# A decoder layer on one core: the attention mask's fill tile made by GpSimd instead of ScalarE

## The chip, the cores and the metric

The kernel runs on one core of a Trainium2 chip. The metric is the device time of one launch in microseconds (us). The times of the kernel before come from three runs; the trace comes from one further, profiled execution of it. The engines are named as in the trace: PE (TensorE; PEld is its weight load), ACT (ScalarE), DVE (VectorE), POOL (GpSimd) and SP (SyncE, which here only issues DMAs). They run side by side, each through its own instructions in program order, and meet at semaphores.

## The reference, cut to what matters

Four sequences of 512 rows with 256 columns go through one layer: a gated convolution, cross attention with a mask, and a mixture of experts. The change lies in the attention, of which this is the core:

```
scores = jnp.einsum('nqd,nkd->nqk', Q, Kp) / jnp.sqrt(jnp.float32(DQ))
scores = jnp.where(mask, jnp.float32(-1000000000.0), scores)
w = jax.nn.softmax(scores, axis=2)
y = jnp.einsum('nqk,nkd->nqd', w, V)
...
x = x + _L0_xattn_ref(_layernorm(x, axis=-1), ctx_1024, ctx_1024, mask_BxSxS2_bk1, ...)
x = x + _L0_ffn_ref(_layernorm(x, axis=-1), ...)
```

The mask is a byte for each of 4 x 512 x 512 scores. The kernel takes it as a number to be added: a byte of 1 becomes -1e30 (MASKED), a byte of 0 becomes 0.

## The kernel before, in words

All of the order is written out by hand: one instruction stream for each engine, with counting semaphores between them.

**First stage.** For each of the four sequences t, PE turns the normalised rows and multiplies by W_in, DVE runs the recurrence, PE multiplies by W_out, ACT takes a tanh, and POOL adds the result to x (L387) and makes the second norm's reciprocal root as a power of -0.5 (`root`, L380). Keys and values of the next sequence, and queries of the one before, are made in between. The queries of the last sequence are made after the stage, inside the attention's opening: DVE normalises the rows (`query_norm`, L631), PE turns them (`query_turn`, L935), ACT and DVE copy them (L443 and L662), and PE multiplies by W_q (`query`).

**Attention.** There are 16 tiles g of 128 query rows (NT = 16). SP loads the mask of tile g, 128 x 512 bytes, into one of two halves of `mask_tile` (`stage`, L302). ACT turns it into numbers in one of two halves of `mask_fill` (`fill`, L481). PE makes the scores in a PSUM bank (`scores`). DVE adds `mask_fill` and takes the row maximum (`softmax_front`, L712), ACT takes the exponential (`exp`, L485), PE turns the probabilities (L1019), ACT copies them (`probs_copy`, L490), PE multiplies by the values (`pv`). DVE then adds the residual, takes the third norm's moments (L618 to L626), POOL makes the root for this one tile (L380, form 128x1) and DVE writes the normalised rows (`normalised`, L631 twice). PE turns these (`row_turn`, L1031), ACT copies them twice (`row_copy`, L496 and L497) and PE makes the router's logits (`route`).

PE's order for tile g (`attend`) is: turn the probabilities of g, scores of g+2, route of g-2, pv of g, turn the rows of g-1. ACT's order in the middle of the stage is: `probs_copy(g)`, `exp(g+1)`, `row_copy(g-1)`, `fill(g+3)`. Between `fill(2, 0)`, the fill of tile 4, and `row_copy(0)` ACT also makes the shared expert's high parts (`sh_high`, L515), once. POOL's whole work in this stage is one `root` for each tile, in a loop.

The semaphores that matter: `s_mt` (a mask tile has landed), `s_fill` (a fill is made; SP's `stage(g)` waits for g-1 of them before it loads over the bytes, DVE waits for g+1 of them), `s_sc` (the scores of a tile are made), `s_top` (DVE has read a fill and has the row maximum), `s_rs1` and `s_rs2` (POOL's roots). All matmuls are recorded under the helper's line L928 or, for transposes, L935, L1019, L1031.

**After the attention.** The shared expert, the routing, and 39 slots of expert work follow. They take the rest of the span and hold none of the changed instructions. SP loads the later experts' weights when the last `pv` is done.

Of the kernel before, what the change touches and what calls it, by code (L numbers as in the profile page):

```python
# [9 lines left out]
ALU = mybir.AluOpType  # L10
ACT = mybir.ActivationFunctionType
# [8 lines left out]
NT = B * QT  # L20
# [15 lines left out]
MASKED = -1e30  # L36
# [4 lines left out]
def decoder_layer(nc, a, out):  # L41
    ctx = ExitStack()
    with ctx:
# [3 lines left out]
        def sem(name):  # L47
            return ctx.enter_context(nc.semaphore(name))
# [26 lines left out]
        with ExitStack() as before_high:  # L75
# [6 lines left out]
            with ExitStack() as raw:  # L82
                def sb_raw(name, shape, dt=F32):
                    return raw.enter_context(nc.sbuf_tensor(name, shape, dt))

                qT_featT = [sb_raw(f"qT_featT{t}", [P, DC, S]) for t in range(B - 1)]
                mask_tile = sb_raw("mask_tile", [P, 2, S], U8)
# [71 lines left out]
        with nc.sbuf_tensor("mask_fill", [P, 2, S], F32) as mask_fill:  # L159
# [53 lines left out]
        s_mt = [sem(f"mask_tile_staged{i}") for i in range(2)]  # L213
        s_kept = sem("rows_kept")
        s_sc, s_fill, s_top, s_ntop, s_exp = (
            sem(n) for n in ("scores", "mask_fill_made", "row_top", "row_neg_top", "probs_made"))
# [139 lines left out]
        @block.gpsimd  # L356
        def _(pool):

            nc.gpsimd.memset(ident[:, :], 0.0).then_inc(s_const, 1)
            nc.gpsimd.memset(before[:, :], 1.0).then_inc(s_const, 1)  # L360
            nc.gpsimd.memset(pad_row[:, :], 0.0).then_inc(s_const, 1)
            pool.wait_ge(s_const, 3)
            nc.gpsimd.iota(pad_row[:, D:D + 1].bitcast(I32), pattern=[[0, 1]], base=B * S,
                           channel_multiplier=1).then_inc(s_zero, 2)
            nc.gpsimd.affine_select(out=ident[:, :], in_=ident[:, :], compare_op=ALU.not_equal, fill=1.0, base=0,
                                    pattern=[[-1, P]], channel_multiplier=1).then_inc(s_id, 1)
            nc.gpsimd.affine_select(out=before[:, :], in_=before[:, :], compare_op=ALU.is_gt, fill=0.0, base=0,
                                    pattern=[[1, P]], channel_multiplier=-1).then_inc(s_before, 1)
            nc.gpsimd.memset(ones[:, :], 1.0).then_inc(s_const, 1)
            for e in range(E):  # L370
                nc.gpsimd.memset(order[:, :, e:e + 1], float(E - e)).then_inc(s_const, 1)
            nc.gpsimd.iota(tile_start[:, :, :], pattern=[[P, SLOT_TILES], [0, E]], base=0, channel_multiplier=0,
                           allow_small_or_imprecise_dtypes=True).then_inc(s_const, 1)

            nc.gpsimd.memset(minus_half[:, :], -0.5).then_inc(s_mhalf, 1)
            pool.wait_ge(s_mhalf, 1)

            def root(rs, mv, m, s_ve, s_rs, n):
                pool.wait_ge(s_ve, n + 1)
                nc.gpsimd.tensor_tensor(rs[:, 0:m], mv[:, :, 1], minus_half[:, 0:m], ALU.pow).then_inc(s_rs, 1)  # L380

            def first_stage(t, more):
                if more:
                    root(rs0, mv0, QT, s_ve0, s_rs0, t + 1)
                for half in range(2):
                    pool.wait_ge(s_th, 2 * t + half + 1)
                    nc.gpsimd.tensor_tensor(x[:, bass.ds(t * QT + 2 * half, 2), :], th[:, half],  # L387
                                            x[:, bass.ds(t * QT + 2 * half, 2), :], ALU.add).then_inc(s_x1, 1)
                root(rs1, mv1, QT, s_ve1, s_rs1, t)

            root(rs0, mv0, QT, s_ve0, s_rs0, 0)
            for t in range(B - 1):
                first_stage(t, True)
            first_stage(B - 1, False)

            root(rs2, mv2, 1, s_ve2, s_rs2, 0)

            nc.gpsimd.iota(rows[:, :, D].bitcast(I32), pattern=[[P, NT]], base=0,
                           channel_multiplier=1).then_inc(s_number, 1)
            with pool.Fori(1, NT) as g:  # L400
                root(rs2, mv2, 1, s_ve2, s_rs2, g)

            pool.wait_ge(s_zeroed, 16)
            pool.wait_ge(s_slot, 1)
            pool.wait_ge(s_number, 1)
            pool.wait_ge(s_kept, NT)
            for k in range(TOP_K):
                for half in range(2):
                    pool.wait_ge(s_wcol, 2 * k + half + 1)
                    for n in range(half * NT // 2, (half + 1) * NT // 2):  # L410
                        nc.gpsimd.indirect_dma_start(  # L411
                            out=slot_in, out_offset=bass.IndirectOffsetOnAxis(ap=slot[:, k, n:n + 1], axis=0),
                            in_=rows[:, n, :], in_offset=None).then_inc(s_sent[k][half], 16)


            for s_ in s_begun:
                pool.wait_ge(s_, 16)
            def add(i, r):
                pool.wait_ge(s_ey, i + 3)
                nc.gpsimd.indirect_dma_start(  # L420
                    out=sums, out_offset=bass.IndirectOffsetOnAxis(ap=slot_row[r][:, D:D + 1].bitcast(I32), axis=0),
                    in_=ex_y[:, r % 2, :], in_offset=None, compute_op=ALU.add).then_inc(s_added, 16)

            for i in range(SLOT_TILES):
                if i >= 1:
                    pool.wait_ge(s_added, 16 * i)
                add(i, i % RING)

        @block.scalar
        def _(act):  # L430
# [10 lines left out]
            def query_copies(t, at=0):  # L441
                act.wait_ge(s_x1T, 2 * t + 1)
                nc.scalar.activation(xn1T[:, 0, :], bank[at][:, :], ACT.Copy).then_inc(s_x1Ta, 1)  # L443

            def query_bias(t, at=4):
                for c in range(DC):
                    act.wait_ge(s_qp, 2 * t + c + 1)
                    nc.scalar.activation(qT_featT[t][:, c, :], bank[at + c][:, :], ACT.Identity,
                                         bias=bias_q[:, c:c + 1]).then_inc(s_q, 1)
# [25 lines left out]
            for t in range(1, B):  # L475
                first_stage(t, True)

            def fill(pair, par):

                act.wait_ge(s_mt[par], 16 * pair + 16)  # L480
                nc.scalar.activation(mask_fill[:, par, :], mask_tile[:, par, :], ACT.Copy, scale=MASKED).then_inc(s_fill, 1)  # L481

            def exp(g, par):
                act.wait_ge(s_ntop, g + 1)
                nc.scalar.activation(prob[:, par, :], bank[par][:, :], ACT.Exp, bias=neg_top[:, par:par + 1],  # L485
                                     scale=SCALE, accum_out=row_sum[:, par:par + 1]).then_inc(s_exp, 1)

            def probs_copy(g, par):
                act.wait_ge(s_pT, g + 1)
                nc.scalar.activation(probT[:, par], bank[2 + par][:, :].rearrange("p (a b) -> p a b", a=QT),  # L490
                                     ACT.Copy).then_inc(s_pTc, 1)

            def row_copy(g):
                act.wait_ge(s_rT, g + 1)
                turned = bank[6][:, 0:D].rearrange("p (c n) -> p c n", c=DC)
                nc.scalar.activation(rowT, turned, ACT.Copy).then_inc(s_rTc, 1)  # L496
                nc.scalar.activation(qT_featT[g // QT][:, :, g % QT * P:(g % QT + 1) * P], turned,  # L497
                                     ACT.Copy).then_inc(s_feat, 1)

            fill(0, 0)  # L500
            fill(0, 1)
            query_copies(B - 1, at=2)
            exp(0, 0)
            query_bias(B - 1, at=6)
            fill(1, 0)
            probs_copy(0, 0)
            exp(1, 1)
            fill(1, 1)
            probs_copy(1, 1)
            exp(2, 0)  # L510
            fill(2, 0)

            act.wait_ge(s_shw, 16 * 3)
            for i in range(2):
# [6 lines left out]
            for g in range(2, NT - 2):  # L521
                probs_copy(g, g % 2)
                exp(g + 1, (g + 1) % 2)
                row_copy(g - 1)
                if g + 3 < NT:
                    fill((g + 3) // 2, (g + 3) % 2)
            probs_copy(NT - 2, 0)
            exp(NT - 1, 1)
            act.wait_ge(s_feat, QT)
# [702 lines left out]
```

## Time and profile before

| what | value |
|---|---|
| median of three runs | 478.75 us |
| lowest and highest of them | 478.7 and 483.5 us |
| the profiled execution's own time | 481.08 us |
| its span, from the first to the last instruction | 479.3 us |
| mean granted PE clock in the span | 0.971 of full speed |
| busy shares of the span | PE 91%, PEld 71%, DVE 45%, ACT 32%, POOL 27% |

The span and all times in the trace are those of the one profiled execution. It was 2.33 us longer than the median of the runs, and 1.78 us of it lie outside the span. A time in the rows further down is counted from the span's start. The busy shares are means over stages that differ: the attention, from about 93 to 172 us, has to be read for itself.

### The profile page before, as it was taken

How to read it: one execution, taken by the hardware profiler on the slowest of the kernel's cores; microseconds unless marked ns; L12 is line 12 of the kernel's file. 1: busy time of each engine (PE TensorE's matmuls, PEld its weight loads, DVE VectorE, ACT ScalarE, POOL GpSimd, SP SyncE). 2: the span in 40 equal slices, each digit the busy share in tenths (PEclk: the TensorE clock that was granted, in tenths of full speed). 3: DMA queues.
4: the chain of work that ended last, by engine and by line, in shares of the span. 5: the costliest groups of instructions: out<-in, count | busy, mean ns of one | idle time of the engine just before them, and what ended most of it. 6: DMA issues, size and time to landing. Idle time of an engine off the chain costs nothing.

```text
span 479.3 us, 6470 instructions
## 1 busy us (share of the span) xinstructions
PE 438.5 (91%) x1978; PEld 338.1 (71%) x1979; DVE 216.1 (45%) x519; ACT 155.5 (32%) x294; POOL 130.7 (27%) x125
## 2 busy tenths in 40 slices
PE   4979999899999987999996999999999999999970
PEld 1554665557777776778774888888888888888850
DVE  2644646538766758364463443323323323322320
ACT  1322233356554553234250242222222222222210
POOL 2121211201111100787700133223223223223320
PEclk9997999999999998999997999999999999999995
DMA  7999012000000054314377132333323323333225
GB/s 237 395 314 282 29 65 98 12 11 13 16 12 16 2 174 176 134 67 144 122 230 253 12 52 49 55 48 52 55 46 54 53 46 55 49 50 55 25 31 186
DMA packets 37460, 45.23 MB, mean 94 GB/s; under 512 B 3360, under 2 KB 30752, under 8 KB 37408
## 3 DMA queue, kind: packets, MB, share of 16 engines
q1 hardware_dynamic: 29440, 35.34, 23.0%
q0 software_dynamic: 7152, 9.34, 12.1%
q10 hardware_dynamic: 848, 0.28, 0.4%
q8 instruction: 12, 0.20, 0.2%
q14 instruction: 8, 0.07, 0.1%
HBM read 28.24 MB, written 18.82 MB: 98 GB/s over the span
## 4 chain that ended last, share of the span: by engine, by line
PE 68%; issue 17%; DVE 7%; ACT 3%; DMA 1%; POOL 1%; POOLq 1%; SPq 0%; DVEq 0%
PE bank L928 57%; PE bank L1082 4%; PE bank L1153 4%; PE bank L1132 2%; DMA early<-in_ctxT 1%; DVE ew_rest L864 1%; DVE feat_rest L762 1%; PE bank L935 1%; ACT ew_high L548 1%; DVE work L783 1%; DVE st L618 1%; DVE work L666 1%; ACT L538 1%; POOL rs L380 1%; POOL x L387 1%
## 5 line engine op out<-in xcount | busy, mean ns | idle before, releaser
L420 POOL DMA_INDIRECT sums<-work x39 | 62.0, 1589 | 166.1 <-ACT work L582 163.6
L928 PE MATMUL bank<-ew_down,work 128*128 x312 | 73.8, 379 | 0.9 <-DVE work L902 0.9
L902 DVE COPY work<-bank 128x512 f32<-128x512 f32 x39 | 27.0, 691 | 103.5 <-PE bank L1153 103.5
L928 PE MATMUL bank<-ew_high,row_high 128*128 x156 | 72.5, 465 | 0.4 <-issue 0.4
L928 PEld LDWEIGHTS bank<-ew_down,work 128*128 128x128 f32 x312 | 59.0, 189 | 10.6 <-issue 1.1
L928 PE MATMUL bank<-ew_high,row_rest 128*128 x156 | 62.3, 400 | 0.0
L928 PE MATMUL bank<-ew_rest,row_high 128*128 x156 | 62.1, 398 | 0.0
L582 ACT ACTIVATE work<-bank,work 128x256 f32<-128x256 f32 x39 | 18.5, 474 | 115.8 <-PE bank L928 103.8
L380 POOL TENSOR_TENSOR rs<-mv,minus_half 128x1 f32<-128x1 f32 (+1 forms) x24 | 16.8, 701 | 114.3 <-DVE mv L626 114.3
L411 POOL DMA_INDIRECT slot_in<-rows_all,slot x32 | 39.0, 1218 | 27.1 <-DVE rows_all L848 17.6
L928 PE MATMUL bank<-work,early 128*128 128x512 f32 x64 | 31.9, 646 | 6.2 <-DVE work L666 5.2
L898 DVE TENSOR_TENSOR work<-work,bank 128x512 f32<-128x512 f32 x39 | 26.8, 687 | 21.5 <-PE bank L928 21.5
L575 ACT ACTIVATE work<-bank 128x512 f32<-128x512 f32 x39 | 23.3, 598 | 35.0 <-PE bank L928 35.0
L928 PEld LDWEIGHTS bank<-ew_high,row_rest 128*128 128x128 f32 x156 | 29.7, 190 | 6.9
L928 PEld LDWEIGHTS bank<-ew_high,row_high 128*128 128x128 f32 x156 | 29.9, 192 | 5.4 <-issue 0.8
L928 PEld LDWEIGHTS bank<-ew_rest,row_high 128*128 128x128 f32 x156 | 29.9, 192 | 4.7
L928 PE MATMUL bank<-ew_gu,work 128*128 128x256 f32 x128 | 31.5, 389 | 0.4 <-ACT work L490 0.2
L1082 PE MATMUL bank<-sh_down,work 128*128 128x256 f32 x128 | 29.9, 385 | 1.5 <-DVE x L788 1.4
L928 PE MATMUL bank<-ew_gu,qT_featT 128*128 128x512 f32 x64 | 29.9, 593 | 0.0
L1082 PEld LDWEIGHTS bank<-sh_down,work 128*128 128x128 f32 x128 | 23.7, 190 | 7.1 <-DVE x L788 3.1
L928 PE MATMUL bank<-feat_high,sh_high 128*128 128x512 f32 x64 | 27.1, 424 | 1.2 <-DVE work L783 1.0
L928 PEld LDWEIGHTS bank<-work,early 128*128 128x128 f32 x64 | 12.8, 207 | 20.5 <-issue 17.2
(129 smaller groups left out, 647.5 us busy)
## 6 DMA issues: line engine op xcount, KB each, us to landing
slot_in<-pad_row SPq DMA_DIRECT2D x1, 5031.0 KB, 27.2
work<-slot_in SPq DMA_DIRECT2D x39, 129.0 KB, 2.1
ew_gu<-in_gate_w SPq DMA_DIRECT2D x8, 512.0 KB, 7.2
ew_gu<-in_up_w SPq DMA_DIRECT2D x8, 512.0 KB, 8.9
ew_down<-in_down_w SPq DMA_DIRECT2D x8, 512.0 KB, 6.9
x<-in_x SPq DMA_DIRECT2D x4, 512.0 KB, 8.4
sums<-x SPq DMA_DIRECT2D x4, 512.0 KB, 3.0
ctx_late<-in_ctxT SPq DMA_DIRECT2D x3, 512.0 KB, 8.9
```

Of the source, the lines that this page charges most:

```text
L380: nc.gpsimd.tensor_tensor(rs[:, 0:m], mv[:, :, 1], minus_half[:, 0:m], ALU.pow).then_inc(s_rs, 1)
L387: nc.gpsimd.tensor_tensor(x[:, bass.ds(t * QT + 2 * half, 2), :], th[:, half], x[:, bass.ds(t * QT + 2 * half, 2), :], ALU.add).then_inc(s ...
L411: nc.gpsimd.indirect_dma_start(out=slot_in, out_offset=bass.IndirectOffsetOnAxis(ap=slot[:, k, n:n + 1], axis=0), in_=rows[:, n, :], in_of ...
L420: nc.gpsimd.indirect_dma_start(out=sums, out_offset=bass.IndirectOffsetOnAxis(ap=slot_row[r][:, D:D + 1].bitcast(I32), axis=0), in_=ex_y[: ...
L575: nc.scalar.activation(ex_act[:, par, :], bank[1 + par][:, :], ACT.Silu).then_inc(s_eact, 1)
L582: nc.scalar.activation(ex_y[:, par, :], bank[6 + par][:, 0:D], ACT.Copy, scale=slot_row[r][:, D + 1:D + 2]).then_inc(s_ey, 1)
L898: tt(ex_hid[:, par, :], ex_act[:, par, :], bank[3 + par][:, :], ALU.mult).then_inc(s_ehid, 1)
L902: nc.vector.tensor_copy(ex_hidT, bank[5][:, :].rearrange("p (a b) -> p a b", a=IC)).then_inc(s_ehTc, 1)
L928: ins = mm(dst, lhsT, rhs, start=(n == 0), stop=(n == len(pairs) - 1))
L1082: ins = mm(bank[6 + q % 2][:, 0:D], cols(sh_hid, i, q), sh_down[:, i, :], start=(i == 0), stop=(i == IC - 1))
L1132: ins = nc.tensor.transpose(bank[0][:, c * P:(c + 1) * P], slot_row[r][:, c * P:(c + 1) * P], ident[:, :])
L1153: ins = nc.tensor.transpose(bank[5][:, c * P:(c + 1) * P], ex_hid[:, par, c * P:(c + 1) * P], ident[:, :])
```

## The change

ACT's sixteen fills go. POOL makes them, with a multiplication of the mask bytes by MASKED. Three of them stand ahead of the first root of the attention (and behind the last root of the first stage, in program order), the fourth behind that root, and then one behind each further root, three tiles ahead. A fill of tile 2 or later first waits until DVE has read the fill two tiles back. POOL's loop over the roots is written out, since the instructions now differ.

```diff
             first_stage(B - 1, False)
 
+            def fill(g):
+                if g >= 2:
+                    pool.wait_ge(s_top, g - 1)
+                pool.wait_ge(s_mt[g % 2], 16 * (g // 2) + 16)
+                nc.gpsimd.tensor_scalar(mask_fill[:, g % 2, :], mask_tile[:, g % 2, :], MASKED, None,
+                                        ALU.mult).then_inc(s_fill, 1)
+
+            fill(0)
+            fill(1)
+            fill(2)
             root(rs2, mv2, 1, s_ve2, s_rs2, 0)
+            fill(3)
 
             nc.gpsimd.iota(rows[:, :, D].bitcast(I32), pattern=[[P, NT]], base=0,
                            channel_multiplier=1).then_inc(s_number, 1)
-            with pool.Fori(1, NT) as g:
+            for g in range(1, NT):
                 root(rs2, mv2, 1, s_ve2, s_rs2, g)
+                if g + 3 < NT:
+                    fill(g + 3)
...
-            def fill(pair, par):
-
-                act.wait_ge(s_mt[par], 16 * pair + 16)
-                nc.scalar.activation(mask_fill[:, par, :], mask_tile[:, par, :], ACT.Copy, scale=MASKED).then_inc(s_fill, 1)
...
-            fill(0, 0)
-            fill(0, 1)
             query_copies(B - 1, at=2)
             exp(0, 0)
             query_bias(B - 1, at=6)
-            fill(1, 0)
             probs_copy(0, 0)
             exp(1, 1)
-            fill(1, 1)
             probs_copy(1, 1)
             exp(2, 0)
-            fill(2, 0)
...
                 row_copy(g - 1)
-                if g + 3 < NT:
-                    fill((g + 3) // 2, (g + 3) % 2)
```

## Rows read from the trace of the kernel before

**Rows 1.** Engines' busy time in one tile's stretch: length, then PE, PEld, DVE, ACT, POOL, clock

```profile
139.30:143.85 4.55, 4.55 (x23) 3.33 (x22) 3.06 (x12) 2.44 (x6) 0.55 (x2) 1.00 0.05 14
```

**Rows 2.** Timeline of the same tile: start, duration, engine, line, operation, [idle before]

```profile
138.08 0.63 ACT L481 ACTIVATE mask_fill<-mask_tile 128x512 f32<-128x512 uint8 x1
138.60 0.60 ACT L490 ACTIVATE work<-bank 128x512 f32<-128x512 f32 x1
...
139.05 0.54 POOL L380 TENSOR_TENSOR rs<-mv,minus_half 128x1 f32<-128x1 f32 x1 [4.01 <-DVE mv L626]
...
139.85 1.97 PE L928 MATMUL bank<-ew_gu,work 128*128 128x256 f32 x8
...
143.55 0.69 DVE L712 CUSTOM_DVE_ANT_0 bank<-bank,mask_fill 128x512 f32<-128x512 f32 x1
```

**Rows 3.** Timeline of the attention's opening, 91 to 99 us

```profile
91.60 3.60 PE L928 MATMUL bank<-ew_gu,qT_featT 128*128 128x512 f32 x8
92.39 1.14 ACT L481 ACTIVATE mask_fill<-mask_tile 128x512 f32<-128x512 uint8 x2
...
93.20 1.02 POOL L380 TENSOR_TENSOR rs<-mv,minus_half 128x4 f32<-128x4 f32 x1 [2.13 <-DVE mv L626]
93.62 0.70 DVE L712 CUSTOM_DVE_ANT_0 bank<-bank,mask_fill 128x512 f32<-128x512 f32 x1 [0.50 <-ACT mask_fill L481]
...
94.49 1.37 DVE L631 TENSOR_SCALAR work<-x,mv,rs 128x256 f32<-128x256 f32 x4
96.00 1.06 PE L935 MATMUL bank<-ident,work 128*128 128x128 f32 x8 [0.81 <-DVE work L631]
...
98.05 3.67 PE L928 MATMUL bank<-work,early 128*128 128x512 f32 x8 [0.99 <-DVE work L662]
```

**Rows 4.** Timeline of ACT in the third tile, 108 to 113 us

```profile
108.95 0.62 ACT L481 ACTIVATE mask_fill<-mask_tile 128x512 f32<-128x512 uint8 x1
109.47 1.99 ACT L515 ACTIVATE sh_high<-sh_gu 128x1024 fp32r<-128x1024 f32 x2
...
111.89 0.60 ACT L490 ACTIVATE work<-bank 128x512 f32<-128x512 f32 x1
```

**Rows 5.** Timeline of PE over three tiles there, the turn of the rows

```profile
109.33 0.38 PE L1031 MATMUL bank<-ident,work 128*128 128x128 f32 x2
...
112.55 1.99 PE L928 MATMUL bank<-ew_gu,work 128*128 128x256 f32 x8
114.38 0.38 PE L1031 MATMUL bank<-ident,work 128*128 128x128 f32 x2
...
118.93 0.38 PE L1031 MATMUL bank<-ident,work 128*128 128x128 f32 x2
```

**Rows 6.** Stretches of 2 us: length, PE's busy time, granted clock, DMA share, GB/s

```profile
96.00:98.00 2.00, 1.06 (x8) 1.00 0.00 0
...
184.00:186.00 2.00, 0.71 (x5) 0.88 0.57 220
186.00:188.00 2.00, 2.00 (x7) 0.50 0.03 10
188.00:190.00 2.00, 2.00 (x8) 0.77 0.00 0
```

**Rows 7.** Timeline of PE around the falls of its clock

```profile
32.77 1.09 PE L935 MATMUL bank<-ident,work 128*128 128x128 f32 x8 [0.75 <-DVE work L631]
36.54 6.46 PE L928 MATMUL bank<-work,early 128*128 128x512 f32 x8 [2.67 <-DVE work L666]
...
185.29 0.56 PE L1119 MATMUL bank<-work,before 128*128 128x128 f32 x2 [2.00 <-DVE work L820]
```

**Rows 8.** POOL's instructions, grouped by line and shape: count | busy us, mean ns

```profile
L387 POOL TENSOR_TENSOR x<-work,x 128x512 f32<-128x512 f32 x8 | 10.1, 1266 | 29.6 <-ACT work L469 29.6
...
L361 POOL MEMSET pad_row<- 128x258 f32 x1 | 0.3, 317 | 0.0
L365 POOL TENSOR_SCALAR_AFFINE_SELECT ident<-ident 128x128 f32<-128x128 f32 x1 | 0.3, 292 | 0.0
```

## The prediction

> **What bounds the kernel now.** I read the busy time of one tile's stretch first, since the means over the span mix stages. Inside the attention PE is busy for the whole 4.55 us of a tile, ACT for 2.44 and POOL for 0.55 [rows 1]. So PE is the bound there, at full clock, and ACT is not short of time. The second view is the timeline of the same tile [rows 2]: what the reader is to see is that ACT's fill sits just ahead of the copy of the probabilities (fill 138.08, copy 138.60 to 139.20), and that PE takes this copy up only at 139.85. The fill delays the copy by half a microsecond, and PE has 0.65 us to spare. In a steady tile the fill therefore costs the kernel nothing today.
>
> The third view is the same timeline at the two places where the steady tile doesn't hold, the opening [rows 3] and the third tile [rows 4, 5]. The time of this change is decided there. The fourth is PE's granted clock in short stretches [rows 6, 7], since the opening is a place with little work for PE.
>
> **Part 1: the fills leave ACT.** Sixteen instructions of about 0.63 us go [rows 2], some 10 us of ACT's time. Thirteen of them lie beside a PE that is busy all the time, or (the first two, at 92.39 [rows 3]) where ACT then waits for PE anyway; they give nothing. The exception is the fill of tile 4, at 108.95. Behind it ACT makes the shared expert's high parts at 109.47 (1.99 us), then the copies, and the probabilities' copy ends at 112.49 [rows 4]. PE's pv of that tile starts at 112.55, right behind it, and the distance from one turn of rows to the next is 114.38 - 109.33 = 5.05 us where the next is 118.93 - 114.38 = 4.55 [rows 5]. PE loses 0.50 us to ACT in that tile. Without the fill ACT is 109.47 - 108.95 = 0.52 us earlier. So this stall goes, nearly whole: **-0.49 us**, after which PE itself is late next. The bounds are -0.52 (the fill's whole spacing) and 0.
>
> **Part 2: the first fill comes behind POOL's last root of the first stage.** This is the main term. POOL runs its instructions in order, and `fill(0)` stands behind the root that starts at 93.20 and ends at 94.22 [rows 3]. Before, ACT had made that fill from 92.39, and DVE's maximum of tile 0 started at 93.62, when PE's scores (from 91.60) were there. (The row puts the last 0.50 us of DVE's wait down to the fill; the fill of tile 0 is the first half of the pair of 1.14 us and was over by about 93.0, so the scores came last.) After, the maximum can start only at 94.22 + T + about 0.08 for the semaphore, where T is the time of one fill on POOL. DVE is later by 94.30 - 93.62 + T = 0.68 + T.
>
> Who is queued behind this wait on DVE: `query_norm`, four instructions from 94.49, which nothing else holds up by then, as the root was done at 94.22. And behind them, through one engine after another, PE's turn at 96.00, for which PE already waits 0.81 us, and PE's query product at 98.05 [rows 3]. PE takes its work in order and has nothing else to do meanwhile. Everything behind is PE's, tile after tile without a gap [rows 1], so the delay stays to the end.
>
> T has no row, as POOL never multiplies a tile by a number in this trace. From below: the memset of 258 columns, which reads nothing, takes 317 ns; 512 columns at the same rate per column are at most 0.63 us. From above: the addition of two 128x512 tiles takes 1.27 us. Between them the select on 128 columns, with one input and one output as the fill has, takes 292 ns; four times that is 1.17 us, and less by what of an instruction doesn't grow with its columns [rows 8]. I take 0.9, between the memset's 0.63 and the select's 1.17, as the select is the nearest of the three in kind and its 1.17 is too dear. So part 2 costs 0.68 + 0.9 = **+1.58 us**, with ends 0.68 + 0.63 = 1.31 and 0.68 + 1.27 = 1.95. The Trainium skill (GPSIMD Engine Reference, Performance versus the Vector engine) gives 769 ns for 512 elements of a tight loop with one input; by it the term would be 1.45.
>
> **Part 3: PE's clock in the opening.** PE waits twice there, 0.81 us and 0.99 us, with only eight short turns of 1.06 us between, and the clock holds at 1.00 [rows 3, 6]. With part 2 the first wait becomes 0.81 + 1.58 = 2.4 us. The trace has two places like it, both with a fall to the lower of the clock's two levels, 1.2 GHz where 2.4 is full: a wait of 2.00 us at 183.3 to 185.3, and a wait of 0.75, eight turns of 1.09 and a wait of 2.67 at 32 to 36.5 [rows 6, 7]. The latter is our opening with its waits in the other order. So I expect the clock to fall here too. The price: the fall at 185.5 took (0.12 + 0.50 + 0.23) x 2 us = 1.70 us of full clock [rows 6]. The eight products after the fall at 36 took 6.46 us, where the same eight take 3.67 at full clock [rows 3, 7]: 2.79 us. I take **+1.70**, since the wait of 2.4 us is nearer to the 2.00 than to the longer pause before 36.54; the ends are 0 and 2.79.
>
> **Part 4: the rest, at nothing.** In a steady tile POOL runs its root at 139.05 to 139.59 and then the fill three tiles ahead, to about 140.5. DVE's maximum of that fill is the one at 143.55, and the next root is due at the same time [rows 2]: 3.0 us of cover, which would be gone only if T were 3.9 us. The new wait on `s_top` asks for a maximum that DVE took 4.5 us before; the roots queued behind it on POOL don't feel it. Fills 1 and 2 stand ahead of the first root, which isn't due until the first tile is through PE; fill 2 waits for a mask tile that SP may load once fill 0 is made. SP's later mask loads are let go by a fill made two tiles earlier, and no other load stands behind them until the attention's end. The loop that is written out costs POOL no more than its instructions' fetch, beside 4 us of idle time for each tile.
>
> **Rivals.** (a) *The clock holds*, as it did through waits of 0.81 and 0.99 us: 1.58 - 0.49 = +1.1 us, 479.85. For it: where the waits fall is what counts, and no place in the trace has exactly these. (b) *Not slower*: the later opening moves everything behind it by a microsecond or so, and with it the pause at 183.3 against whatever decides the clock. If the fall at 185.5 doesn't come, its 1.70 us come back: with (a), 1.58 - 0.49 - 1.70 = -0.6, 478.15. It decides once the clock holds at both places; against it, PE's wait of 2.00 us there stays as long as it was. (c) *The clock takes the dearer of the two prices*: 1.58 - 0.49 + 2.79 = +3.9, 482.6. (d) *POOL becomes the bound*: if a fill took 5 us, root and fill would need 0.54 + 5.0 + 0.1 = 5.6 us where a tile has 4.55, and some twelve tiles would each lose 1.1: +13 and, with the first fill's 5.7, over +18. It decides from T = 3.9, three times the dearest row of this size. (e) *POOL and DVE shut each other out*: fill 1 follows fill 0 at once on POOL, while DVE's maximum is released 0.08 us later and reads a fill from the same memory; if it had to wait until fill 1 is done, T is paid twice: 481.55 + 0.9 = 482.4. Against it, POOL's addition at 128x512 takes the same 1.27 us in all eight places, whatever DVE does beside it [rows 8]. The Trainium skill (SBUF — State Buffer, Who interferes with whom) bears on this: the two engines share a pair of ports under an exclusive lock, and whoever comes second blocks; but a DVE instruction with at most one input in SBUF, outside its two-port modes, is free of it, and the maximum has its other input in PSUM. By that, (e) doesn't come. That the change doesn't do what it says I can't see a way for: the fills are plainly on POOL.
>
> **How the numbers follow.** Forecast: 1.58 - 0.49 + 1.70 = +2.8 us. On the profiled execution that is 481.08 + 2.8 = 483.9; as the terms are differences, I put them on the median of the runs, 2.33 us lower: 478.75 + 2.8 = **481.5**. Chances: forecast 0.45, (a) 0.27, (b) 0.09, (c) 0.09, (d) 0.04, (e) 0.06. The low end of the range is (a) with the shortest fill and 0.3 of scatter: 478.75 + 1.31 - 0.52 - 0.3 = 479.2. The high end is (c) with the longest fill and no more: 478.75 + 1.95 - 0.49 + 2.79 = 483.0, and I add 0.5 for the scatter, as one of the three runs lay 4.7 us above the others: 483.5. Outside are (b) and (d) and a little of (c), less than 2 in 10.
>
> A change of 1%, 4.8 us, is about what a measurement of this kernel can tell from no change; the runs before spread by that much. Slower by over 1% are (d), and (c) or (e) with a long fill: 0.08. Faster by over 1% would need a gain that no row offers: 0.02. Within 1%: 0.90.
>
> **What would show it.** Right: the first fill on POOL starts at about 94.2, DVE's maximum of tile 0 at about 95.2, PE's turns of the last queries at 97.6 after a wait of about 2.4 us; the tiles stay at 4.55 us and the 5.05 of the third becomes 4.55; the granted clock falls to 0.50 between 97 and 104 us. Wrong: a fill of more than 1.3 us or under 0.6, a clock that holds at 1.00 there, a steady tile longer than 4.55, or a third tile still at 5.05. What would upset the forecast most is a fill whose time is far from the rows of POOL that I scaled it from.

## The result and the profile after

| | kernel before | changed kernel |
|---|---|---|
| median of 20 runs each | 480.88 us | 486.49 us |
| lowest to highest | 478.7 to 483.5 | 483.3 to 488.0 |
| span of the profiled execution | 479.3 | 485.2 |
| mean granted clock of PE | 0.971 | 0.969 |

The ratio is 1.0116, with a 95% interval of 1.0097 to 1.0135: slower by about 5.6 us. The forecast had the sign and the place, and half of the size: +2.8 us, with an upper end of 483.5 us. The measured time lies above it.

In the changed kernel's trace the lines stand a little lower: the fill is L401 on POOL, DVE's maximum L714, the normalisation L633, PE's turns L937 and its products L930. The opening, from the timeline (start, duration, engine, line, operation, idle before), answers to [rows 3]:

```profile
93.30 1.02 POOL L380 TENSOR_TENSOR rs<-mv,minus_half 128x4 f32<-128x4 f32 x1 [2.14 <-DVE mv L628]
94.40 3.08 POOL L401 TENSOR_SCALAR mask_fill<-mask_tile 128x512 f32<-128x512 uint8 x2
...
96.09 0.70 DVE L714 CUSTOM_DVE_ANT_0 bank<-bank,mask_fill 128x512 f32<-128x512 f32 x1 [2.88 <-POOL mask_fill L401]
...
96.96 1.92 DVE L633 TENSOR_SCALAR work<-x,mv,rs 128x256 f32<-128x256 f32 x4
97.76 1.58 POOL L401 TENSOR_SCALAR mask_fill<-mask_tile 128x512 f32<-128x512 uint8 x1 [0.28 <-DMA mask_tile<-in_mask]
99.03 1.06 PE L937 MATMUL bank<-ident,work 128*128 128x128 f32 x8 [3.73 <-DVE work L633]
...
101.08 6.68 PE L930 MATMUL bank<-work,early 128*128 128x512 f32 x8 [0.98 <-DVE work L664]
```

The root ends at 94.32, 0.10 us later than before, as this execution runs late by that much from the stage ahead. Then three things are to be read. The pair of fills takes 3.08 us, 1.54 each, and the maximum starts behind the first of them, 96.09 - 93.62 - 0.10 = 2.37 us later than in [rows 3]. The four normalisations behind it take 1.92 us where they took 1.37, so that PE's turns come 99.03 - 96.00 - 0.10 = 2.93 us later, after a wait of 3.73 us. And the eight query products take 6.68 us where they took 3.67. The clock says why; these are stretches of 2 us: length, PE's busy time, granted clock, DMA share and GB/s:

```profile
98.00:100.00 2.00, 0.97 (x8) 1.00 0.11 33
100.00:102.00 2.00, 1.02 (x2) 0.58 0.12 33
102.00:104.00 2.00, 2.00 (x4) 0.50 0.00 0
104.00:106.00 2.00, 2.00 (x3) 0.50 0.00 0
106.00:108.00 2.00, 2.00 (x7) 0.72 0.00 0
108.00:110.00 2.00, 2.00 (x8) 1.00 0.00 0
```

Half speed, 1.2 GHz, for nearly all of the products' time (0.54 on average from 101.08 to 107.59), where [rows 6] has 1.00 in the opening. PE's turns of the rows, three tiles on, answer to [rows 5]:

```profile
115.36 0.38 PE L1033 MATMUL bank<-ident,work 128*128 128x128 f32 x2
...
118.09 1.97 PE L930 MATMUL bank<-ew_gu,work 128*128 128x256 f32 x8
119.90 0.38 PE L1033 MATMUL bank<-ident,work 128*128 128x128 f32 x2
```

115.36 against 109.33 is 6.03 us late: within rounding 0.10 + 2.93 + 3.01, the last the products'. The next turn follows after 4.54 us, not 5.05: half a microsecond comes back, as forecast, and the lag is 119.90 - 114.38 = 5.52. From there a tile takes 4.55 us as before, with POOL's busy time up from 0.55 to 2.11 us and ACT's down from 2.44 to 1.93 [rows 1]:

```profile
139.30:143.85 4.55, 4.55 (x24) 3.34 (x23) 3.23 (x12) 1.93 (x6) 2.11 (x2) 1.00 0.06 18
```

So in the profile 5.5 of the span's 5.9 us are there by 120 us: 5.94 from the opening and 0.10 from the stage ahead, less the half microsecond of the third tile. What follows depends on where the later falls of the clock lie in the two executions. The one at 185 us [rows 6] didn't come in this one, though PE's wait ahead of it is 2.0 us again. The chains of work that ended last, of the kernel before and then of the changed kernel, and the clock in the latter:

```profile
185.29 0.56 PE bank L1119 x2
194.50 3.72 PE bank L1082 x16
```

```profile
190.83 0.46 PE bank L1121 x2
199.70 3.72 PE bank L1084 x16
```

```profile
190.00:192.00 2.00, 1.17 (x7) 1.00 0.14 52
```

The lag shrinks by it from 190.83 - 185.29 = 5.54 us to 199.70 - 194.50 = 5.20, that is by 0.34 us. A further fall comes in both executions, at 256 us before and at 264 us here, and behind it the lag grows again, to 6.14 us at PE's last products (469.11 against 462.97).

### The profile page after: what moved, and what is told of

It reads as the page before. It is cut to its first block, busy times and chain, and to the rows that moved or that the text cites. A ratio compares the mean times of both kernels' runs of the same rounds, so it can differ in the third digit from the quotient of the medians.

```text
span 485.2 us, 6438 instructions
## 1 busy us (share of the span) xinstructions
PE 440.3 (91%) x1978; PEld 338.2 (70%) x1979; DVE 219.0 (45%) x519; ACT 147.4 (30%) x278; POOL 156.0 (32%) x141
## 4 chain that ended last, share of the span: by engine, by line
PE 82%; DVE 8%; ACT 3%; issue 2%; POOL 1%; DMA 1%; POOLq 0%; SPq 0%; DVEq 0%
PE bank L930 70%; PE bank L1084 4%; PE bank L1155 4%; PE bank L1134 2%; PE bank L1021 1%; DMA early<-in_ctxT 1%; PE bank L937 1%; DVE ew_rest L866 1%; DVE feat_rest L764 1%; ACT ew_high L550 1%; DVE work L633 1%; DVE st L620 1%; DVE work L785 1%; PE bank L1033 1%; DVE work L668 1%
## 5 line engine op out<-in xcount | busy, mean ns | idle before, releaser
L930 PE MATMUL bank<-ew_down,work 128*128 x312 | 73.8, 379 | 0.9 <-DVE work L904 0.9
L930 PE MATMUL bank<-ew_high,row_high 128*128 x156 | 72.7, 466 | 0.4 <-issue 0.4
L930 PEld LDWEIGHTS bank<-ew_down,work 128*128 128x128 f32 x312 | 59.0, 189 | 10.6 <-issue 1.1
L930 PE MATMUL bank<-ew_high,row_rest 128*128 x156 | 62.5, 401 | 0.0
L930 PE MATMUL bank<-ew_rest,row_high 128*128 x156 | 62.4, 400 | 0.0
L930 PE MATMUL bank<-work,early 128*128 128x512 f32 x64 | 35.0, 697 | 6.1 <-DVE work L668 5.2
L930 PEld LDWEIGHTS bank<-ew_high,row_rest 128*128 128x128 f32 x156 | 29.9, 191 | 7.0
L930 PEld LDWEIGHTS bank<-ew_high,row_high 128*128 128x128 f32 x156 | 30.0, 192 | 5.5 <-issue 0.8
L930 PEld LDWEIGHTS bank<-ew_rest,row_high 128*128 128x128 f32 x156 | 30.1, 193 | 4.8
L930 PE MATMUL bank<-ew_gu,work 128*128 128x256 f32 x128 | 31.4, 388 | 0.3 <-ACT work L499 0.2
L930 PE MATMUL bank<-ew_gu,qT_featT 128*128 128x512 f32 x64 | 29.9, 593 | 0.0
L930 PEld LDWEIGHTS bank<-work,early 128*128 128x128 f32 x64 | 13.9, 225 | 22.1 <-issue 18.9
L930 PE MATMUL bank<-feat_high,sh_high 128*128 128x512 f32 x64 | 26.4, 413 | 1.2 <-DVE work L785 1.0
```

Of the source, the lines that this page charges most:

```text
L930: ins = mm(dst, lhsT, rhs, start=(n == 0), stop=(n == len(pairs) - 1))
```

## The experiments

Two theories stood against each other: that the whole loss lies in the opening, and that POOL's fills cost something in every tile, since the normalisation beside each fill is slower now. The second has a row on its side, DVE's instructions grouped by shape (count | busy us, mean ns), of the changed kernel and then of the kernel before:

```profile
L633 DVE TENSOR_SCALAR work<-work,mv,rs 128x256 f32<-128x256 f32 x16 | 9.0, 562 | 1.4 <-POOL rs L380 1.4
```

```profile
L631 DVE TENSOR_SCALAR work<-work,mv,rs 128x256 f32<-128x256 f32 x16 | 6.6, 411 | 1.4 <-POOL rs L380 1.4
```

### rest_alone

```diff
-            fill(0)
-            fill(1)
+            pool.wait_ge(s_fill, 2)
             fill(2)
...
+            fill(0, 0)     # on ScalarE, as in the kernel before
+            fill(0, 1)
             query_copies(B - 1, at=2)
```

> The fills of tiles 0 and 1 go back to ScalarE, where they stood; GpSimd makes the other fourteen. GpSimd waits for the two first fills ahead of its own, so that the counts keep their order. Theory (the whole loss lies in the opening, where the first fill stands behind GpSimd's root: the maximum 2.4 us later, the turns of the last queries 2.9 us later, and a fall of the clock behind that, 3.0 us): the turns start at about 96, the clock holds at 1.00, the third tile takes 4.55 us where it took 5.05, and the time is that of the kernel before less 0.5, ratio 0.999. The maximum's normalisation in the opening may be slowed by up to 0.5 us where the fill of tile 2 runs beside it. Rival (the fills cost something in every tile, as the normalisation beside each fill takes 0.59 us where it took 0.41): fourteen tiles at 0.2 us, nearly 3 us slower than before, ratio 1.006.

Measured: ratio 0.9986, interval 0.9961 to 1.0010. The third tile took 4.55 us and the clock held; the normalisation in the opening took 1.67 us beside the fill of tile 2, and PE waited 1.10 us for the turns:

```profile
95.16 1.67 DVE L639 TENSOR_SCALAR work<-x,mv,rs 128x256 f32<-128x256 f32 x4
95.63 1.66 POOL L401 TENSOR_SCALAR mask_fill<-mask_tile 128x512 f32<-128x512 uint8 x1 [0.74 <-DMA mask_tile<-in_mask]
...
96.97 1.06 PE L943 MATMUL bank<-ident,work 128*128 128x128 f32 x8 [1.10 <-DVE work L639]
99.02 3.67 PE L936 MATMUL bank<-work,early 128*128 128x512 f32 x8 [0.99 <-DVE work L670]
```

Fourteen fills on POOL cost nothing that can be measured, although the normalisation was as slow in every tile (562 ns on average): that time is hidden behind PE. The rival of 1.006 lies outside the interval.

### opening_alone

```diff
+            fill(0)        # on GpSimd, behind the last root of the first stage
+            fill(1)
             root(rs2, mv2, 1, s_ve2, s_rs2, 0)
...
-            fill(0, 0)
-            fill(0, 1)
...
+            act.wait_ge(s_fill, 2)
             fill(1, 0)
```

> The kernel before with only the fills of tiles 0 and 1 moved to GpSimd, behind its last root of the first stage; ScalarE makes the other fourteen as before, behind one wait for the first two. Theory (all of the loss is in the opening): the turns of the last queries about 3 us later, the clock falls in the profile behind them, the third tile stays at 5.05 us; with 2.9 + 3.0 us 5.9 us slower than before, ratio 1.012, and slower than the changed kernel by the 0.5 us of the third tile. Rival (the cost lies in every tile): two of sixteen fills, under 1 us, ratio 1.001.

Measured: ratio 1.0090, interval 1.0061 to 1.0118. PE's turns came after a wait of 3.44 us, and the clock fell with them: they took 1.77 us where they had taken 1.06, and the products 5.79. (This profiled execution took 488.47 us, 2.6 us over the median of the twelve.)

```profile
98.15 1.77 PE L942 MATMUL bank<-ident,work 128*128 128x128 f32 x8 [3.44 <-DVE work L638]
100.90 5.79 PE L935 MATMUL bank<-work,early 128*128 128x512 f32 x8 [0.99 <-DVE work L669]
```

Two of the sixteen fills bring most of the loss. It is less than the 1.012 I had expected, and with the run before it the two halves make 1.0076, where the whole change has 1.0116; the three intervals together leave room for that difference of 0.004, just so. One part of it has a row: the fill of tile 2 isn't on POOL here, and the normalisation took 1.63 us, not 1.92.

### wait_filled

```diff
             pe.wait_ge(s_v, 2 * B)
+            pe.wait_ge(s_q, 2 * (B - 1) + HEAD)
+            for n in range(3):
+                mm(bank[4][:, :], kT[:, 0, 0:P], kT[:, 0, 0:S], start=True, stop=True)
             query_turn(B - 1, at=2)
```

> The changed kernel, with three matmuls of 128x512 in TensorE's order ahead of the turn of the last queries. They multiply keys by keys into a bank that nothing reads before it is written anew, some 2.75 us beside the wait of 3.73 us; the outputs are as before. Theory (a part of the loss is a fall of the clock that follows the long wait): TensorE waits for about 1 us, the clock holds at 1.00, the eight query products take 3.7 us where they took 6.7, and the time is 3.0 us under the changed kernel's: about 2.4 us slower than before, ratio 1.005. Rival (the clock falls for another reason): the products still take 6.7 us, ratio 1.012.

Measured: ratio 1.0058, interval 1.0029 to 1.0087. PE's timeline:

```profile
95.90 2.74 PE L1058 MATMUL bank<-ew_gu 128*128 128x512 f32 x6
99.71 1.09 PE L937 MATMUL bank<-ident,work 128*128 128x128 f32 x8 [1.07 <-DVE work L633]
101.79 3.67 PE L930 MATMUL bank<-work,early 128*128 128x512 f32 x8 [0.99 <-DVE work L664]
```

(The trace records each of these matmuls as two, hence x6.) The work is for nothing, and the kernel gets faster by it: 1.0116 - 1.0058 is 2.8 us, near the 3.0 us of the products. So the fall of the clock follows from the long wait, and it is about half of the loss; the share is known only roughly, as the interval of this ratio is 1.4 us wide to either side. The other half, 2.8 us, fits the delay itself less the third tile's gain, 2.93 - 0.5 = 2.4 us.

### first_two_earlier

```diff
             for t in range(B - 1):
                 first_stage(t, True)
+            fill(0)
+            fill(1)
             first_stage(B - 1, False)
-            fill(0)
-            fill(1)
             fill(2)
```

> All sixteen fills on GpSimd as in the changed kernel, but those of tiles 0 and 1 stand ahead of its last round of the first stage, where it idles from about 80 to 88 us. Theory (the place of the first fill in GpSimd's order is what costs, not the engine): the opening is as in the kernel before, the third tile takes 4.55 us; the time is that of before less 0.5 us, ratio 0.999. Rival (GpSimd's fills cost in every tile): as the run that leaves the first two on ScalarE, 3 us slower, ratio 1.006.

Measured: ratio 1.0002, interval 0.9975 to 1.0029. With all sixteen fills on POOL the loss is gone: the place in POOL's order was the cost, not the engine. But the half microsecond of the third tile didn't show, and the opening says where it may have gone:

```profile
93.18 0.70 DVE L714 CUSTOM_DVE_ANT_0 bank<-bank,mask_fill 128x512 f32<-128x512 f32 x1 [0.50 <-PE bank L930]
...
94.03 1.54 POOL L399 TENSOR_SCALAR mask_fill<-mask_tile 128x512 f32<-128x512 uint8 x1 [0.23 <-DVE top L714]
94.05 1.99 DVE L633 TENSOR_SCALAR work<-x,mv,rs 128x256 f32<-128x256 f32 x4
96.18 1.06 PE L937 MATMUL bank<-ident,work 128*128 128x128 f32 x8 [1.42 <-DVE work L633]
...
98.23 5.37 PE L930 MATMUL bank<-work,early 128*128 128x512 f32 x8 [0.98 <-DVE work L664]
```

The maximum is on time (it waits for PE's scores, the 0.50 us that [rows 3] puts down to the fill). But its end releases the fill of tile 2, which now runs beside the four normalisations: 1.99 us, PE's wait 1.42 and in this execution a fall of the clock.

### earlier_and_clear

```diff
             first_stage(B - 1, False)
 
+            pool.wait_ge(s_xn1, B)
             fill(2)
```

on top of the run before.

> All sixteen fills on GpSimd; those of tiles 0 and 1 ahead of its last round of the first stage, and that of tile 2 held until VectorE has normalised the rows of the last queries. Theory (beside the first fill's place, what the opening loses is the normalisation held up by a fill that runs beside it: 1.99 us for four where they took 1.37, a wait of 1.42 us on TensorE, and a fall of the clock behind it in the profile): the four take 1.37 us, TensorE waits 0.81 us, the clock holds in the profile, the time is that of before less 0.5 us, ratio 0.999. Rival (the fall behind the run with the first two earlier is the clock's scatter and not that wait's doing): the normalisation takes 1.37 us, but the clock falls as often, ratio 1.000 to 1.002.

Measured: ratio 0.9960, interval 0.9935 to 0.9986. The opening is back to what it was, with POOL's third fill behind the normalisation:

```profile
94.40 1.37 DVE L634 TENSOR_SCALAR work<-x,mv,rs 128x256 f32<-128x256 f32 x4
```

```profile
95.92 1.06 PE L938 MATMUL bank<-ident,work 128*128 128x128 f32 x8 [0.81 <-DVE work L634]
97.97 3.67 PE L931 MATMUL bank<-work,early 128*128 128x512 f32 x8 [0.99 <-DVE work L665]
```

The third tile takes 4.55 us. By this interval the version beats the kernel before, and plainly the changed kernel. The gain is more than I had expected with 0.999: the rows account for 0.5 us of the 1.9, and the interval's near end is a gain of 0.7 us. Over the whole span these twelve runs show a mean granted clock of 0.98 (median) and those of the kernel before 0.971, while in the opening it is 1.00 in both profiles. So what more there is goes with the clock; at which place, and whether the change does it or chance, is not shown.

### earlier_clear_filled and before_filled

```diff
+            pe.wait_ge(s_q, 2 * (B - 1) + HEAD)
+            mm(bank[4][:, :], kT[:, 0, 0:P], kT[:, 0, 0:S], start=True, stop=True)
             query_turn(B - 1, at=2)
             pe.wait_ge(s_z, 2 * B)
+            mm(bank[4][:, :], kT[:, 0, 0:P], kT[:, 0, 0:S], start=True, stop=True)
             query(B - 1, 2 * B, at=6)
```

once on top of the run before, once in the kernel before.

> The same, with one matmul of 128x512 (0.92 us, keys by keys into a bank that is written anew before it is read) in each of TensorE's two waits of the opening. Theory (the opening stands at the edge of a fall of the clock even in the kernel before, and its runs spread by that): the clock never falls there, the time is 0.5 to 1.5 us under the kernel before, ratio 0.997 to 0.999. Rival (the opening of the kernel before never loses its clock, the spread comes from the later falls): the two matmuls gain nothing and delay by 0.1 us each; ratio 0.999 to 1.000, no better than the run without them.

> The kernel before with the same two matmuls in TensorE's two waits of the opening, and nothing else. Theory (the opening of the kernel before loses its clock in a part of its runs): the median falls by 0.5 to 1 us, ratio 0.998 to 0.999. Rival (it never does): ratio 1.000, at most 0.2 us more.

Measured: 0.9988 (0.9964 to 1.0012) and 0.9986 (0.9956 to 1.0016). Neither differs from the kernel before by more than its interval, and filling didn't improve the version that was clear already. As 0.9988 and 0.9960 have the same order of fills and intervals that overlap, a part of the 0.9960 may be chance. Whether the kernel before loses its clock in the opening in some of its runs is left open: a gain of 0.2% would look like this, and so would none.

### fill_forms

```diff
+            trials = [lambda: nc.gpsimd.memset(f32_in, 0.0),
+                      lambda: nc.gpsimd.tensor_scalar(f32_out, u8_in, MASKED, None, ALU.mult),
+                      lambda: nc.gpsimd.tensor_scalar(f32_out, f32_in, MASKED, None, ALU.mult),
...
+                      lambda: nc.gpsimd.tensor_copy(f32_out, u8_in)]
```

> The kernel before with six GpSimd instructions one after the other in its idle time between 3.4 and 12.4 us, on a tile that nothing else uses then: a memset of 128x512, the fill's multiplication from bytes and from 4-byte floats at 512 and at 128 columns, and a copy from bytes at 512. The disputed cost is that of one fill, 1.54 us, where I had scaled 0.9 us from other instructions. Theory (the multiplication has a dear part per column on GpSimd, whatever it reads): 1.5 us from bytes and from floats, 0.4 to 0.5 at 128 columns. Rival (reading bytes is what makes it dear): 0.8 to 1.0 us from floats, 1.5 from bytes, and the copy from bytes about 1.5 as well.

```profile
3.45 0.53 POOL L381 MEMSET mask_fill<- 128x512 f32 x1
4.07 1.52 POOL L382 TENSOR_SCALAR mask_fill<-mask_fill 128x512 f32<-128x512 uint8 x1
5.67 1.49 POOL L383 TENSOR_SCALAR mask_fill<-mask_fill 128x512 f32<-128x512 f32 x1
7.24 0.53 POOL L384 TENSOR_SCALAR mask_fill<-mask_fill 128x128 f32<-128x128 uint8 x1
7.85 0.53 POOL L385 TENSOR_SCALAR mask_fill<-mask_fill 128x128 f32<-128x128 f32 x1
8.45 0.61 POOL L386 CAST mask_fill<-mask_fill 128x512 f32<-128x512 uint8 x1
```

Bytes or floats make next to no difference, 1.52 and 1.49 us, and the copy from bytes takes 0.61. The dear part is the multiplication: (1.52 - 0.53) / 384 columns is 2.6 ns for each column, and some 0.2 us that don't grow with them. At 128 columns it takes 0.53 us, a little over the 0.4 to 0.5 that I expected.

### written_only

```diff
-                nc.gpsimd.tensor_scalar(mask_fill[:, g % 2, :], mask_tile[:, g % 2, :], MASKED, None,
-                                        ALU.mult).then_inc(s_fill, 1)
+                nc.gpsimd.memset(mask_fill[:, g % 2, :], 0.0).then_inc(s_fill, 1)
```

> The changed kernel with a memset to zero in place of each of GpSimd's sixteen multiplications, at the same places and with the same waits; the mask is left out of the computation. The instruction reads nothing and takes 0.53 us at 128x512 where the multiplication takes 1.5. Theory (VectorE's normalisation is held up by what GpSimd reads beside it; the late opening is 0.7 us and the first fill's own time): the maximum of tile 0 is about 1.35 us later than before, the four normalisations take 1.37 us, the one beside each later fill 0.41 us; TensorE waits about 2.2 us for the turns, its clock falls behind them, and the time lies 2.5 to 3.5 us above the kernel before, ratio 1.006. Rival (GpSimd's writes hold VectorE up as well): 0.5 to 0.6 us beside each fill as with the multiplication.

Measured: ratio 1.0031, interval 1.0008 to 1.0054.

```profile
92.34 0.98 POOL L401 MEMSET mask_fill<- 128x512 f32 x2
93.05 0.70 DVE L713 CUSTOM_DVE_ANT_0 bank<-bank,mask_fill 128x512 f32<-128x512 f32 x1 [1.76 <-POOL mask_fill L401]
...
93.91 1.66 DVE L632 TENSOR_SCALAR work<-x,mv,rs 128x256 f32<-128x256 f32 x4
94.71 0.71 POOL L401 MEMSET mask_fill<- 128x512 f32 x1 [1.38 <-DMA mask_tile<-in_mask]
```

```profile
95.72 1.07 PE L936 MATMUL bank<-ident,work 128*128 128x128 f32 x8 [2.35 <-DVE work L632]
97.77 3.67 PE L929 MATMUL bank<-work,early 128*128 128x512 f32 x8 [0.98 <-DVE work L663]
```

Two of the expectations missed. The clock held in this execution, after a wait of 2.35 us where it had fallen once after 1.42, and the time lies under the expected 1.006. That the one explains the other isn't shown: the profiled execution took 481.47 us, 1.5 us under the median of the ten. And the four normalisations still took 1.66 us beside the third memset, which itself took 0.71 where the form alone takes 0.53, while the normalisation beside each later memset took 0.41 as in the kernel before. So reading on POOL is not all that holds DVE up; which of its accesses do is left open. What the run does show is that the first fill's own length matters: with 0.5 us for 1.5 the loss of the changed kernel shrinks from 1.0116 to 1.0031, and in the profile the late root alone, with a short fill, still leaves PE a wait of 2.35 us. How much of the difference is the clock's stays open, and this kernel leaves the mask out, so what follows the attention works on other numbers.

## Why the prediction was wrong, point by point

**Part 1, right.** The stall of the third tile went: 5.05 to 4.54 us, and it is gone as well in the runs rest_alone, first_two_earlier and earlier_and_clear.

**Part 2, the path right, the size too small: 1.58 forecast, 2.93 measured.** This is the step that failed first. T, the time of one fill, was 1.54 us, not 0.9, and outside my bounds of 0.63 to 1.27; a fill of more than 1.3 us was one of the signs by which I said I would be wrong. I had scaled it from instructions of other kinds and taken the addition of two tiles as an upper end, as if reading two tiles had to be dearer than multiplying one. Here it was the kind of instruction that decided, not what it reads: a copy from bytes takes 0.61 us, a multiplication of the same bytes 1.52 and one of floats 1.49 (fill_forms). The select's own rate misled me in the same way: 292 ns for 128 columns, where the multiplication takes 530. The Trainium skill's 769 ns for 512 elements (GPSIMD Engine Reference, Performance versus the Vector engine), which I had set beside it, is half of what is measured here. A second term I had costed at nothing: the four normalisations, 1.92 us for 1.37, as POOL's fills run beside them. And between the fill's end and the maximum lie another 0.15 us, beside the 0.08 between root and fill that I had counted.

**Part 3, the fall came, in part by luck, and its price was too small: 1.70 forecast, 3.01 measured** in the profile, some 2.8 by the run that fills the wait. I chose the cheaper of two rows as the one "nearer" to a wait of 2.4 us. With 3.73 us the wait was longer than that, and the row that I had named as the dearer end, the same eight products at 2.79 us more, was the one that fitted: the same work in the same order. The cheaper row wasn't a price for this place at all: where the fall at 185 us stayed out, 0.34 us came back and not 1.70, since the path there runs for the most part through DVE, while in the opening everything waits for PE. The fall itself I had forecast behind a wait of 2.4 us, and it came behind one of 3.73; at 2.4 it might have stayed out. The clock held after 2.35 us in written_only, it fell after 1.42 in first_two_earlier, and behind the 2.0 us at 185 us it fell in the kernel before and held in the changed kernel. So more than the wait's length decides, and what does is left open.

**Part 4, right for the steady tile, not for the opening.** A steady tile stays at 4.55 us. POOL's 2.1 us fit in, the waits on `s_top` are not felt, and DVE's slower normalisation is hidden too (rest_alone). But I had put fills 1 and 2 at nothing because POOL's next root isn't due yet. I asked only whom they delay on POOL, and not who works beside them: they are what holds up the four normalisations, 0.55 us on PE's path.

**The rivals.** (e) was near the truth in kind and wrong in place. The maximum, with one of its inputs in PSUM, was not held: 0.70 us in every version, as the Trainium skill has it (SBUF — State Buffer, Who interferes with whom). But the normalisation was, with one tensor and two columns of numbers from SBUF; it takes 0.41 us for 256 columns in both kernels where POOL is idle. By the rule in that section of the Trainium skill it would go free, or wait until the fill is over. Measured, it loses some 0.3 us, twice in a fill of 1.54 us at most, and ends before the fill does; POOL's fill is longer by 0.16 us at most (1.66 us in rest_alone, and 1.50 in earlier_and_clear, where it stands behind the normalisation). The measurement decides: the normalisation is neither free nor locked out. (c) had the right price for the clock, and with the true T and the normalisations it gives 2.93 - 0.49 + 2.79 = +5.2, close to the 5.6 measured. (a), (b) and (d) didn't come, though the fall at 185.5 us that (b) speaks of was absent from the changed kernel's profile, worth 0.34 us there.

**The range.** It missed by two things that add up. Its upper end took T up to 1.27 and nothing for the normalisations: with the measured terms, 2.93 - 0.49 + 3.01 = +5.45 us, the forecast on the same base would have been 478.75 + 5.45 = 484.2. And the base was the median of three runs, 478.75 us; over 20 runs the kernel before has 480.88, which is 2.1 us more and adds to the time, not to the difference.

## What to carry to other kernels

When work moves to another engine, its place in that engine's order comes ahead of its price: here fourteen of sixteen fills cost nothing that could be measured, and the first two brought most of the loss, since they stood behind an instruction that waits for the stage before. Moved ahead of that instruction, into an idle time that the trace shows, the same work costs nothing (1.0002), and with the third fill held back as well it was a little faster in one set of runs (0.9960, 0.9935 to 0.9986). And price a moved instruction from a row of its own operation on the new engine; where there is none, leave the dear end open and look for who else works beside it, and ask of any longer wait of TensorE what the slower clock behind it will cost.

## What the runs showed of the hardware

- GpSimd multiplies a 128x512 tile by a number in 1.49 to 1.52 us, from bytes as from floats, and in up to 1.66 us beside VectorE's normalisation; it copies the same bytes into floats in 0.61 us and writes zeros in 0.53.
- VectorE's normalisation of 128x256 (one tensor and two columns from SBUF) takes 0.41 us alone and 0.67 to 0.74 at worst where it runs beside a GpSimd fill; VectorE's maximum, with one input from PSUM, takes 0.70 us either way.
- Three matmuls that compute nothing, 2.74 us in a wait of 3.73, made the kernel some 2.8 us faster; in the profile TensorE kept its 2.4 GHz for the products behind them, 3.67 us where they had taken 6.68.
- A wait of 2.0 us at the same place of the program was followed by a fall of TensorE's clock in one execution (0.50 at 186 to 188 us, kernel before) and by none in another (1.00 at 190 to 192 us, changed kernel).
